# Cross attention's loop: the first of two small jobs moves from behind the odd step to behind the even step

## The edit

Of a pair's small jobs the first `len(jobs) // 2` are now issued on PE behind the even step's value sums; the others stay behind the odd step's. With one job nothing moves. The list TURNS, and with it each job's bank and what the bank waits for, stays as it was; so do the orders of ScalarE, VectorE and GpSimd.

```diff
                         if 1 <= k <= KEND and units:
                             sums(s - 2)
+                        jobs = aux_of(k) if k >= 0 else ()
+                        for kind, i in jobs[:len(jobs) // 2] if half == 0 else ():
+                            small_job(kind, i)
                     if 1 <= k <= KEND and not units:
                         sums(2 * k - 2)
                         sums(2 * k - 1)
-                    for kind, i in aux_of(k) if k >= 0 else ():
+                    for kind, i in jobs[len(jobs) // 2:]:
                         small_job(kind, i)
```

## What the kernel has to compute

```python
qh = (q @ Wq + bq).reshape(B, LQ, HEADS, D_K).transpose(0, 2, 1, 3)      # LQ = 256
kh = (k @ Wk + bk).reshape(B, LKV, HEADS, D_K).transpose(0, 2, 1, 3)     # LKV = 4096
vh = (v @ Wv + bv).reshape(B, LKV, HEADS, D_K).transpose(0, 2, 1, 3)
scores = jnp.einsum('bhqd,bhkd->bhqk', qh, kh) * scale
attn = jax.nn.softmax(scores, axis=-1)
out = jnp.einsum('bhqk,bhkd->bhqd', attn, vh)
...
x = x + _L0_xattn_ref(_layernorm(x, axis=-1), ctx_512, ctx_512, ...)
```

## The kernel as it stood

| | |
|---|---|
| time, median of 3 runs | 753.13 us (748.81 to 753.3) |
| the profiled execution | 745.5 us, span 743.8 us, mean granted clock 0.956 |
| PE busy | 675.5 us, 91% |
| VectorE (DVE) busy | 507.9 us, 68% |
| ScalarE (ACT) busy | 450.2 us, 61% |
| GpSimd (POOL) busy | 93.2 us, 13% |

### Its profile

How to read it: one execution, slowest core, us unless ns; L and a number is a source line. 1 busy time by engine, 2 the same in 40 slices (tenths; PEclk the granted TensorE clock), 3 DMA queues, 4 the chain that set the end, 5 groups by cost and what they waited for, 6 DMA issues and landing times. The chain is left out here.

```text
span 743.8 us, 16785 instructions
## 1 busy us (share of the span) xinstructions
PE 675.5 (91%) x6944; PEld 423.0 (57%) x6944; DVE 507.9 (68%) x949; ACT 450.2 (61%) x660; POOL 93.2 (13%) x164
## 2 busy tenths in 40 slices
PE   5898999999999999999999897989995669769995
PEld 3553455555555555556555455776663545459884
DVE  5688898877788968898899103758664667662224
ACT  2532687787777877878778895445555246442222
POOL 1203310022220033200006200010000100020000
PEclk9999999999999999999999999979998869968998
DMA  8779155356335633564371000041000070000000
GB/s 282 151 120 142 41 77 67 45 72 86 48 47 80 86 51 41 83 86 56 45 137 3 1 2 1 1 175 67 2 1 1 1 226 2 11 5 2 1 1 28
DMA packets 23876, 44.15 MB, mean 59 GB/s; under 512 B 8825, under 2 KB 17273, under 8 KB 20917
## 3 DMA queue, kind: packets, MB, share of 16 engines
q1 hardware_dynamic: 22840, 42.30, 31.9%
q10 hardware_dynamic: 960, 0.79, 0.4%
HBM read 17.13 MB, written 0.52 MB: 24 GB/s over the span
## 5 line engine op out<-in xcount | busy, mean ns | idle before, releaser
L662 DVE TENSOR_REDUCE mx<-ps 128x1 f32<-128x512 f32 x448 | 282.6, 685 | 50.8 <-PE ps L774 50.0
L596 ACT ACTIVATE PT<-ps 128x1024 f32<-128x1024 f32 x256 | 259.9, 1025 | 57.9 <-PE ps L792 57.3
L808 PE MATMUL ps<-PT,Vg 128*32 128x256 f32 x2048 | 159.9, 390 | 0.9 <-issue 0.7
L774 PE MATMUL ps<-stack,QSx 48*128 48x512 f32 x512 | 135.4, 495 | 2.6 <-DVE mx L668 1.0
L792 PE MATMUL ps<-QTx,stack 50*128 50x256 f32 x1024 | 112.5, 286 | 5.1 <-ACT QTx L617 2.8
L792 PEld LDWEIGHTS ps<-QTx,stack 50*128 50x128 f32 x1024 | 103.2, 187 | 21.5 <-ACT PT L596 8.3
L774 PEld LDWEIGHTS ps<-stack,QSx 48*128 48x128 f32 x512 | 53.7, 183 | 103.6 <-DVE mx L662 59.0
L808 PEld LDWEIGHTS ps<-PT,Vg 128*32 128x32 f32 x2048 | 42.2, 108 | 36.5 <-ACT PT L596 2.2
L1546 ACT ACTIVATE PT<-ps 128x1024 f32<-128x1024 f32 x32 | 32.8, 1026 | 31.5 <-PE ps L1374 31.5
L1602 DVE TENSOR_REDUCE Qg<-ps 128x2 f32<-128x512 f32 x64 | 41.1, 684 | 12.7 <-PE ps L1350 12.2
L668 DVE TENSOR_REDUCE mx<-ps 128x2 f32<-128x1024 f32 x32 | 37.5, 1220 | 3.5 <-PE ps L774 3.3
(11 more groups left out here) (284 smaller groups left out, 826.7 us busy)
## 6 DMA issues: line engine op xcount, KB each, us to landing
stack<-kpt SPq DMA_DIRECT2D x180, 128.0 KB, 4.6
ctxn<-in_ctx_dram SPq DMA_DIRECT2D x8, 512.0 KB, 10.8
ctxT<-in_L_ffn_w_dram SPq DMA_DIRECT2D x8, 512.0 KB, 6.9
big<-in_L_ffn_w_dram SPq DMA_DIRECT2D x8, 512.0 KB, 7.5
stack<-kpt SPq DMA_DIRECT2D x20, 64.0 KB, 2.8
kpt<-in_L_attn_Wqkv_w_dram SPq DMA_DIRECT2D x1, 768.0 KB, 4.7
X<-in_x_dram SPq DMA_DIRECT2D x1, 512.0 KB, 5.0
out_dram<-X SPq DMA_DIRECT2D x2, 256.0 KB, 2.1
```

The lines of the kernel that those rows point to most:

```text
L596: act.activation(PTs[s % 4], ST[s % 2], ACT.Exp, scale=SCALE).then_inc(s_probs, 1)
L662: dve.tensor_reduce(mx[:, g % 2, u % 8, u // 8:u // 8 + 1], max_bank(n), AX.X, ALU.max).then_inc(s_max_reduced, 1)
L774: pe.matmul(max_bank(n), QSx[t, g % 2, r // 2, :], stack[t, g % 2, r // 4, 512 * c:512 * c + 512], start=True, stop=True).then_inc(s_max_s ...
L808: mm = pe.matmul(ACC[32 * j:32 * j + 32, 0:L], Vg[:, g % 2, v0:v0 + 32], PTs[s % 4][:, L * j:L * j + L], start=(t == 0), stop=(t == SPG - 1))
```

## Measured

Slower: a run takes 2.7% more time than it did.

The changed kernel took 769.67 us (median of four runs; 766.84 to 773.21) against 753.07 us before (four runs, 748.81 to 753.3): ratio 1.0269, 95% interval 1.0217 to 1.0322, slower. The executions of either kernel fall in two groups (before: 748.81, and 753.01 to 753.3; after: 766.84 and 766.91 at a mean granted clock of 0.953, and 772.44 and 773.21 at 0.942 and 0.944), so the medians, 16.60 us apart, mix them; group against group it is 18.1 and 19.7 us.

What follows compares the result with a forecast made beforehand. The prediction took PE and VectorE, in step and both full in plain steps, to bound the loop. Two bank waits, together 1.1 us a pair, 20 times, add 22 us to the kernel before: 775 us, range 762 to 784.

Steps and rivals of the forecast that it cites:

- Slower, about 775 us: Whole kernel: two bank waits in pairs with two jobs make it slower, 775 us, 762 to 784; chance 0.88.
- 20 times: Loop: each of the 20 pairs with two jobs loses 1.1 us to both waits, 22 us together.
- First term: PE, behind the even step's sums: the moved job waits for VectorE to reduce the pair's second unit, some 0.65 us.
- Second term: Next pair's second unit: waits for ScalarE's read of the moved job behind the odd step's exponent, about 0.4 to 0.55 us.
- Nothing gives it back: Loop's plain steps: PE and VectorE are both full, so none of the 22 us lost is regained.
- The prediction's rival: VectorE's gaps behind jobs: two hide 0.65 us of reductions twice; with bank waits hidden, 20 x 0.6 us saved, 741 us; faster 0.04.

## Review

### Why the prediction was right, and where its terms were mis-sized

**The main cause.** Small jobs and maximum units (the matmuls whose row maxima VectorE reduces) take turns in three PSUM banks, the buffers that PE writes. A pair is two steps, even and odd, with two units each. The moved job kept its turn behind all four units of its pair, while PE now issued it after only two. Its bank was that of the pair's second unit, so it waited for a reduction that VectorE had not finished: in the pair with two K jobs it started 1.89 us behind the even step's units, instead of 1.12 us where it had no wait. PE kept to its order of issue and stood idle for 0.54 us ahead of the job, so everything behind it moved back as well. Over the stretch of the loop that holds all 20 moved jobs the change cost 19.67 us (290.82 to 310.49 us). The kernel before with nothing but that wait added, and no job moved, lost 10.78 us there. The changed kernel with turns in the order of issue, and with ScalarE reading the first job between the two exponents, lost none (290.18 us; whole kernel 749.1 us, ratio 0.9982).

**Slower, about 775 us.** The forecast was 775 us, 762 to 784; the kernel took 769.67 us. Its sum for the loop was 22 us, 1.1 us for each of 20 pairs; the trace shows 19.67, a mean of 0.98. The direction held, and so did the two waits that made up the sum. Its division did not, nor did "20 times": 20 jobs moved, but only 18 met the first wait. In the other two pairs PE already stood still for ScalarE's turned queries, and VectorE had reduced the second unit by then. That the total came so close is in part luck, as errors of both signs met in it.

**First term: PE stands still 0.65 us for the bank of the pair's second unit.** The mechanism held in 18 pairs, the size was somewhat low. Against the kernel in which no job waits, the job starts 1.89 - 1.12 = 0.77 us later; the row itself shows 0.54 us of idle PE. Most of the difference is in the hand-over: without a wait, the job's weight loads and its first matmuls start before the value sums have ended by the profile (157.65 and 157.86 us, against 158.05). With the wait alone the pair took 0.60 us more.

**Second term: the next pair's second unit waits 0.4 to 0.55 us for ScalarE's read of the moved job.** This step failed in size. With ScalarE's read alone moved ahead of the odd step's exponent the stretch got 2.60 us shorter, a mean of 0.13 us a pair, a third or less of what was forecast (the forecast's own numbers, 2.55 - 2.15, give 0.40; its upper end is not worked out). Two things closed the gap in the pair with two K jobs. The read ended about 2.4 us behind the odd step's units, not 2.55: the exponent ahead of it started 0.78 us behind them. And PE reached the next pair later than forecast, 2.27 us behind the odd step's units instead of 2.15; 2.40 - 2.27 leaves 0.13. The forecast size came out only in the two pairs without the first wait, some 0.43 us: there ScalarE had a group's sums to read first (0.38 us).

**What the prediction left out.** Those later 0.12 us are a wait of their own. The pair's second job takes the bank of the pair's third unit, and behind only one step VectorE has just finished that one: the job started 1.28 us behind the odd step's units, 0.16 us more than where it had no wait. This is read from the rows; no run took that wait away alone. A stop earlier in the chain can hide a later one: the terms of such a sum are not independent.

**"Nothing gives it back."** This held: with the wait alone, 0.60 us in the pair shown became 10.78 us over the stretch, 18 waits at 0.60 us. VectorE lay idle for 1.58 + 0.99 us in the changed pair, against 1.71 us before.

**The way to a faster kernel.** The prediction's rival was that two gaps instead of one would hide twice the reductions that VectorE still has left when a job begins, and save 0.6 us a pair. Where the bank waits were taken away this was put to the test: the pair took 4.19 us against 4.24, 0.05 us saved. VectorE's idle time was 0.81 + 0.80 us in place of 1.71. A step with a job took PE 2.1 us without any wait for VectorE, so the reductions left over had nothing to hide behind it.

**What a rotation of banks turns on.** Three banks were in rotation in every kernel here, and with the jobs in the same places the stretch took 290.18, 307.89, 310.49 or 317.34 us, depending on whose bank came next and when it was read. The Trainium skill, Perfetto Trace Analysis, Optimizing Tensor Performance, "Matmuls", has independent matmul groups rotate through different PSUM banks, so that reading one overlaps the matmuls of the next. The trace agrees: in the kernel before ScalarE began to read the first K job at 160.95 us, while the matmuls of both ran until 161.74 us.

### What to carry to other kernels

When work is moved within an in-order queue, look up what its buffer waits for: a turn fixed by a list goes on waiting for its old neighbour, and a wait that the work moved past used to cover comes into the open. Move the turn and the reader's place along with the work; moving the turn alone gave the slowest of these kernels (775.63 us), since the wait only passed to another reader. Add up waits along one chain in order of time, since a stop can shorten the next, and look in every pair for a wait that is there already: here two of 20 had one.

### What the runs showed of the hardware

TensorE's granted clock differed between executions at the start of the loop, before any moved job. In all six profiled executions PE was busy for only 2.60 to 2.62 us from 65 to 70 us, and from 70 to 75 us the granted clock was 0.66 to 0.79. From 75 to 95 us, in four stretches of 5 us, the kernel before had 1.00 throughout, and so had the changed kernel with both further edits; in the changed kernel it was

```profile
75.00:80.00 5.00, 4.42 (x20) 2.35 (x24) 4.59 (x8) 1.81 (x3) 0.00 (x0) 0.78 0.27 84
80.00:85.00 5.00, 5.00 (x32) 1.99 (x28) 2.02 (x4) 2.55 (x4) 1.89 (x2) 0.50 0.00 0
85.00:90.00 5.00, 5.00 (x41) 2.05 (x43) 2.50 (x5) 2.86 (x4) 1.45 (x2) 0.69 0.00 0
```

(busy time and instructions of PE, PEld, VectorE, ScalarE and GpSimd, then the granted clock, the share of the DMA engines and GB/s), and 1.00 again from 90 to 95 us. At 0.50, the lower of the clock's two levels (1.2 GHz), PE was busy all the time and started 32 matmuls in 5 us; in the kernel before, at 1.00, it started 56 from 80 to 85 us. The kernel with only the wait added had the same dip (0.76, 0.50, 0.72). The first group's sums were read at 130.02 and 129.74 us in these two, and at 124.71 to 125.92 us in the other four. By these times the dip was worth some 4 to 5 us. What decides whether it comes was not tried.
